# The last attention takes in its own tokens, batch by batch, on stacks shared with the attention before

### Which function is being tuned?

```python
x = x + tanh(g_xattn[2]) * _L2_xattn_ref(layernorm(x), ctx, ctx, Wq, Wk, Wv, Wp, bp)   # roped
x = x + tanh(g_ffn[2])   * _L2_ffn_ref(layernorm(x), W1, b1, W2, b2, Wr, br)           # first FFN
x = x + tanh(g_xattn[3]) * _L3_xattn_ref(layernorm(x), ctx, ctx, W_proj, b_proj)       # banded
x = x + tanh(g_ffn[3])   * _L3_ffn_ref(layernorm(x), router_w, up_w, down_w)

def _L2_ffn_ref(x, W1, b1, W2, b2, Wr, br):
    logits = x @ Wr + br
    idx, gates = argmax(logits), max(softmax(logits))
    # each token: gate * (gelu(x @ W1[idx] + b1[idx]) @ W2[idx] + b2[idx])

def _L3_xattn_ref(q, k, v, W_proj, b_proj):      # 16 heads of 8 features
    scores = where(abs(i - j) > 64, -inf, qh @ kh.T * scale)
    return softmax(scores) @ vh @ W_proj.T + b_proj
```

### What does the change do?

The gathers, the update of x and the normalisation leave the first FFN. They are put into the banded attention, for one batch (two tiles) at a time: batches 0 to 2 ahead of its loop over units, batches 3 to 7 inside the loop. The banded attention uses the stacks of the roped one, whose unused query rows are still zero; so the clears of the stacks go, and one transfer writes the rows of ones of the key stack, one more per unit the zero rows of the query stack. So that the query stack keeps its zeros, the first FFN holds the low half of its W1 in place of W1 and the high half in the key stack. The table of sorted tiles, its constants and PE's reads of it move to the end of the roped attention.

```diff
 # roped_attention
+                pe.wait_ge(expert_ready, 1)
+                R.own_expert = [pe.value_load(R.ex[0:1, i:i + 1], min_val=0, max_val=E - 1) for i in range(SORTED_TILES)]
...
-        w1h, w1l = (x[:, 1:3].rearrange("p r h n -> p (r h n)") for x in (QS, KS))
+        w1h, w1l = KS[:, 1:3].rearrange("p r h n -> p (r h n)"), w2["W1"].bitcast(F32R)
...
+                chain(v.tensor_copy(R.total[:], MISC[:, S + TPB * E:S + (TPB + 1) * E]))
+                (the table, 17 small operations, as before in first_ffn)
 # first_ffn
-                pe.wait_ge(expert_ready, 1)
-                own_expert = [pe.value_load(ex[0:1, i:i + 1], min_val=0, max_val=E - 1) for i in range(NTL)]
+                own_expert = R.own_expert
...
-                for s in range(2):
-                    g.wait_ge(y_stored[s], 16 * ((NG + 1 - s) // 2))
-                for q in range(NC):
-                    for t in range(CH * q, CH * (q + 1)):
-                        g.indirect_dma_start(rows[:, t, :], None, c.rows_out, ...)
-                    if q >= 1:
-                        rstd_of(q - 1)
-                rstd_of(NC - 1)
 # banded_attention(c, L, w, gate, next_loads, stacks=None, arrive=None); GpSimd
+                    for s, count in arrive.stored:
+                        g.wait_ge(s, count)
+                    for i in range(4):
+                        gather(i)
+                    rstd_in(0)
+                    gather(4)
+                    gather(5)
+                    rstd_in(1)
+                    for i in range(6, NT):
+                        gather(i)
+                        if i == 8:
+                            rstd_in(2)
...
+                        if arrive and h == 4 and t % 2 == 0 and (t + 6) // 2 < B:
+                            rstd_in((t + 6) // 2)
+                        if arrive and h == 6 and t % 2 == 1 and (t + 5) // 2 < B:
+                            add_bias((t + 5) // 2)
 # VectorE
+                def update_in(b):
+                    v.wait_ge(rows_back[b], 16 * TPB)
+                    for t in range(TPB):
+                        i = TPB * b + t
+                        v.scalar_tensor_tensor(c.x[:, i, :], rows[:, i, :], arrive.gate[:, i:i + 1], c.x[:, i, :], ALU.mult,
+                                               ALU.add).then_inc(x_added, 1)
+                    v.wait_ge(x_added, TPB * (b + 1))
+                    (bn_stats and bn_aggr of the two tiles)
+                def normalise_in(b):
+                    v.wait_ge(in_mv, TPB * (b + 1))
+                    v.wait_ge(in_rstd, 2 * (b + 1))
+                    need(v, in_turned, b)
+                    (tensor_scalar of the two tiles)
+                    v.memset(va[:], 1.0).then_inc(zeroed, 1)
+                    update_in(0)
+                    normalise_in(0)
+                    update_in(1)
+                    normalise_in(1)
...
-                        if t == 0 and h in (3, 6):
-                            v.memset(KS[:, 2 + h // 3].bitcast(F32), 1.0).then_inc(k_cleared, 1)
+                        if t == 0 and h in (3, 6) and not stacks:
+                            clear_k(2 + h // 3)
+                        if arrive and h == 2 and even and (t + 6) // 2 < B:
+                            update_in((t + 6) // 2)
+                        if arrive and h == 3 and not even and (t + 5) // 2 < B:
+                            normalise_in((t + 5) // 2)
 # SyncE
-                    if u >= RING:
+                    if stacks or u >= RING:
                         sp.dma_start(QS[SHIFT_ROW:SHIFT_ROW + 2, r, :, :].bitcast(F32),
                                      c.zrow[0:2, :].unsqueeze(1).broadcast_to([2, HU, S])).then_inc(stacked[u % RING], 16)
 # PE, two transposes a batch, and ScalarE, one copy a batch
+                        if arrive and h == 5 and not even and (t + 5) // 2 < B:
+                            turn_in((t + 5) // 2)
```

More of the change, by code:

```diff
@@ L204, in banded_attention @@
     SHIFT_ROW = 3 * DH
-    stack_loads = lambda u: 16 * sum(7 if n >= RING else 6 for n in range(u % RING, u + 1, RING))
+    stack_loads = lambda u: 16 * sum(7 if stacks or n >= RING else 6 for n in range(u % RING, u + 1, RING))
     pre = f"L{L}_"
@@ L219, in banded_attention @@
     ct_in, stacked = [ct_in0, ct_in1], [sem(f"stacked{r}") for r in range(RING)]
+    if arrive:
+        rows_back = [sem(f"rows_back{b}") for b in range(B)]
+        ones_in, x_added, in_stats, in_mv, in_rstd, in_normed, in_turned, in_ready = (
+            sem(n) for n in ("shift_ones_loaded", "rows_added", "in_stats", "in_mv", "in_rstd", "in_normed", "in_turned",
+                             "in_ready"))
     with ExitStack() as own:
@@ L223, in banded_attention @@
         parts = sb("parts", [P, 2, 4, S], F32R)
-        QS = sb("q_stack", [P, RING, HU, S], F32R)
-        KS = sb("k_stack", [P, RING, HU, S], F32R)
+        QS, KS = stacks or (sb(n, [P, RING, HU, S], F32R) for n in ("q_stack", "k_stack"))
+        if arrive:
+            rows = sb("rows", [P, NT, D])
+            in_st, in_mvs = sb("in_st", [P, TPB, 6]), sb("in_mvs", [P, TPB, 2])
+            in_ve, in_rs = sb("in_ve", [P, TPB]), sb("in_rs", [P, TPB])
+            in_xn = sb("in_xn", [P, TPB, D])
         q_cleared, k_cleared = sem("q_stack_cleared"), sem("k_stack_cleared")
@@ L254, in stack @@
                     need(sp, t_ready, (u - RING + 1) * HU)
-                    if u < RING:
+                    if u < RING and not stacks:
                         sp.wait_ge(q_cleared, u + 1)
@@ L275, in _ @@
                 load_ctx(1)
+                if arrive:
+                    both = KS[SHIFT_ROW:SHIFT_ROW + 2].rearrange("p r h (a n) -> p (r h a) n", n=P)
+                    sp.dma_start(both.bitcast(F32), c.ones[0:2, :].unsqueeze(1).broadcast_to([2, RING * HU * TPB, P])).then_inc(
+                        ones_in, 16)
                 stack(0)
@@ L320, in scores @@
                         pe.wait_ge(stacked[u % RING], stack_loads(u))
+                        if arrive and u == 0:
+                            pe.wait_ge(ones_in, 16)
                     masked = not masked_by_max(h)
@@ L392, in turn_ln, with turn_in @@
                     m.then_inc(xT_ready, 1)
+                def turn_in(b):
+                    pe.wait_ge(in_normed, TPB * (b + 1))
+                    if b >= 3:
+                        need(pe, resid, (2 * b - 10) // 2 + 1)
+                    need(pe, in_ready, b)
+                    for t in range(TPB):
+                        m = pe.transpose(TOK[:, t * P:(t + 1) * P], in_xn[:, t, :], c.ident[:])
+                    m.then_inc(in_turned, 1)
                 for s, all_loads in w["loaded"]:
                     pe.wait_ge(s, all_loads)
+                if arrive:
+                    turn_in(0)
                 project_qk(0)
                 project_v(0)
+                if arrive:
+                    turn_in(1)
                 project_qk(1)
@@ L424, in _ @@
                                 project_qk((t + 3) // 2)
+                        if arrive and h == 5 and t == 0:
+                            turn_in(2)
+                        if arrive and h == 5 and not even and (t + 5) // 2 < B:
+                            turn_in((t + 5) // 2)
                         if h == 6 and even and 0 <= b4 < B:
@@ L465, in copy_ln, with copy_in @@
                              TOK).then_inc(xnT_ready, 1)
+                def copy_in(b):
+                    act.wait_ge(in_turned, b + 1)
+                    act.copy(c.xnT[:, batch(b), :].rearrange("p t n -> p (t n)"), TOK).then_inc(in_ready, 1)
                 for s, all_loads in w["loaded"]:
@@ L469, in _ @@
                 for b in range(2):
+                    if arrive:
+                        copy_in(b)
                     split_q_high(b)
@@ L485, in _ @@
                             copy_normed(b4)
+                        if arrive and h == 6 and t == 0:
+                            copy_in(2)
+                        if arrive and h == 6 and not even and (t + 5) // 2 < B:
+                            copy_in((t + 5) // 2)
                         if T:
@@ L494, in _, with gather, rstd_in, add_bias @@
             def _(g):
[L495 to L499, removed]
+                def gather(i):
+                    g.indirect_dma_start(rows[:, i, :], None, c.rows_out, bass.IndirectOffsetOnAxis(arrive.out_slot[:, i:i + 1], 0),
+                                         bounds_check=SORTED_TILES * P - 1, oob_is_err=False).then_inc(rows_back[i // TPB], 16)
+                def rstd_in(b):
+                    g.wait_ge(in_mv, TPB * (b + 1))
+                    need(g, in_normed, TPB * b)
+                    g.tensor_scalar(in_ve[:], in_mvs[:, :, 1], LN_EPS, None, ALU.add).then_inc(in_rstd, 1)
+                    g.wait_ge(in_rstd, 2 * b + 1)
+                    g.tensor_tensor(in_rs[:], in_ve[:], c.mhalf[:, 0:TPB], ALU.pow).then_inc(in_rstd, 1)
+                def add_bias(b):
+                    if arrive:
```

(150 more changed lines are left out.)

112 lines of the change are left out of this document (23 added, 89 removed).

### What does the profiler show before the change?

One profiled execution on the slowest core, in us unless ns is written; L12 is line 12 of the kernel. 1 busy time (PEld: TensorE's weight loads), 2 busy tenths in 40 slices (PEclk: granted clock), 3 DMA queues, 4 the chain that ended last, 5 costly groups with the idle time before them and its releaser, 6 DMA issues. The chain is left out here.

```text
span 1549.2 us, 28848 instructions
## 1 busy us (share of the span) xinstructions
PE 1274.1 (82%) x9084; PEld 1034.3 (67%) x9084; DVE 1041.4 (67%) x3224; ACT 794.4 (51%) x1946; POOL 595.8 (38%) x975
## 2 busy tenths in 40 slices
PE   3899788995899999999555888854915999779998
PEld 2677555995688888887343666634914777558887
DVE  5788553455677887776686777843335788478776
ACT  1456542201678877776450544542301556458886
POOL 6477610001344544443334001126054677712222
PEclk9999888997899999999675999986955999789999
DMA  3554010001800000000004652202115653043110
GB/s 76 104 69 58 8 65 1 1 1 39 238 5 5 5 5 2 1 2 1 0 1 56 102 88 46 37 14 44 34 33 72 116 86 40 1 63 68 42 62 14
DMA packets 67946, 66.04 MB, mean 43 GB/s; under 512 B 8757, under 2 KB 55622, under 8 KB 67798
## 3 DMA queue, kind: packets, MB, share of 16 engines
q1 hardware_dynamic: 66038, 60.60, 20.8%
q0 software_dynamic: 1760, 3.61, 1.1%
HBM read 31.36 MB, written 12.58 MB: 28 GB/s over the span
## 5 line engine op out<-in xcount | busy, mean ns | idle before, releaser
L2719 POOL TENSOR_SCALAR L_pn<-L_pn,L_rs 128x256 f32<-128x256 f32 x128 | 138.7, 1084 | 191.9 <-DVE L_rs L2741 189.3
L449 ACT ACTIVATE L_pt<-bank 128x384 f32<-128x384 f32 x256 | 122.2, 491 | 72.0 <-PE bank L336 70.6
L513 POOL TENSOR_SCALAR_AFFINE_SELECT L_pt<-L_pt 128x254 f32<-128x254 f32 x256 | 104.9, 410 | 94.3 <-ACT L_pt L449 93.2
L2675 ACT ACTIVATE L_pn<-bank,L_nm 128x256 f32<-128x256 f32 x256 | 119.3, 473 | 23.3 <-DVE L_nm L2764 23.3
L325 PE MATMUL bank<-L_k_stack,L_q_stack 128*128 128x192 f32 x512 | 123.6, 331 | 5.0 <-DVE L_mx L574 5.0
L2143 DVE TENSOR_TENSOR F_hl<-F_hs,F_hh 128x512 fp32r<-128x512 f32 x128 | 101.9, 822 | 36.4 <-ACT F_hh L2080 36.4
L336 PE MATMUL bank<-L_q_stack,L_k_stack 128*128 128x192 f32 x512 | 100.5, 282 | 6.6 <-DMA L_q_stack<-L_sh 6.4
L519 POOL TENSOR_SCALAR_AFFINE_SELECT L_pt<-L_pt 128x254 f32<-128x254 f32 x256 | 104.9, 410 | 0.0
L1105 DVE TENSOR_REDUCE L_mx<-bank 128x2 f32<-128x512 f32 x128 | 85.1, 680 | 27.4 <-PE bank L815 26.8
L2764 DVE TENSOR_REDUCE L_nm<-bank 128x2 f32<-128x512 f32 x128 | 87.6, 685 | 20.0 <-PE bank L2551 18.7
L325 PEld LDWEIGHTS bank<-L_k_stack,L_q_stack 128*128 128x128 f32 x512 | 92.2, 211 | 10.2 <-DVE L_mx L574 7.4
(11 more groups left out here) (460 smaller groups left out, 3724.1 us busy)
## 6 DMA issues: line engine op xcount, KB each, us to landing
L_q_stack<-L_parts SPq DMA_DIRECT2D x144, 64.0 KB
L_k_stack<-L_parts SPq DMA_DIRECT2D x144, 64.0 KB
expert_rows<-zrow SPq DMA_DIRECT2D x8, 1024.0 KB, 9.9
F_gb<-gate_rows SPq DMA_DIRECT2D x32, 256.0 KB, 3.7
L_ct<-in_ctxT SPq DMA_DIRECT2D x32, 128.0 KB, 4.7
place_middle<-in_F_W SPq DMA_DIRECT2D x16, 256.0 KB, 5.4
place_last<-in_F_W SPq DMA_DIRECT2D x16, 256.0 KB, 5.7
place_first<-in_F_W SPq DMA_DIRECT2D x9, 256.0 KB
```

Of the source, the lines that this page charges most:

```text
L449: act.activation(pt[:, n % PR, :, :], src, ACT.Exp, scale=scale).then_inc(p_ready, 1)
L513: g.affine_select(out=far, in_=far, compare_op=ALU.is_ge, fill=0.0, base=-1, pattern=[[WINDOW, TPB], [-1, P - 1]], channel_multiplier=1).t ...
L2675: act.activation(pn[:, n % 4, t, :], NPS[n % 2][:, t * S:(t + 1) * S], ACT.Exp, bias=nm[:, n % 4, t:t + 1], accum_out=sm[:, n % 4, t:t + 1 ...
L2719: g.tensor_scalar(pn[:, n % 4, 0, :], pn[:, n % 4, 0, :], rs[:, n % 4, 0:1], None, ALU.mult).then_inc(norm0_ready, 1)
```

### What were the times without the change?

| | before |
|---|---|
| median of 3 runs (lowest to highest) | 1550.95 us (1548.17 to 1554.73) |
| profiled execution, time / span | 1550.96 / 1549.2 us |
| PE, VectorE, ScalarE, GpSimd busy | 82%, 67%, 51%, 38% of the span |
| roped attention: last VectorE operation (the expert totals) | starts at 1041.96 us |
| first FFN: first operation | starts at 1047.30 us |
| first FFN: the last product of PE before the gathers | starts at 1125.36 us |
| banded attention: first operation | starts at 1162.71 us |

### Did it help?

The kernel now needs 0.9% less time.

The kernel with the change takes 1536.12 us (median of 5 runs, 1534.19 to 1539.74) against 1552.05 us before (5 runs, 1548.17 to 1554.73): ratio 0.991, 95% interval 0.9888 to 0.9932. The profiled executions have spans of 1549.2 us before and 1534.2 us after, 15.0 us apart.

A forecast was written before the change was run, and what follows sets the result against it. Only latency was taken to bound the stretch from the first FFN's last product to the banded attention's first scores; -26.5 + 2 + 3 = -21.5 us gave 1529.5 us, 8 times in 10 between 1522 and 1538.

The forecast's parts named there:

- the overlap: Between first gather and first projection: projection waits for one batch alone, starting near 1138 us, 27 us earlier.
- what is paid back: Costs set against the earlier scores: 2 us for later gathers and 3 us net in the banded loop.
- one more transfer: From stacking to first scores in the banded attention: the 13.0 us of before plus one transfer of 0.65 us.
- The first FFN's start: PE's 23 moved loads hold the roped block open until 1059 us; the first transpose comes about 2 us later.
- The gathers' landing: Ahead of the first projection: two gathers, 1.3 us apart, land some 2.6 us after issue.
- The loop: Banded attention: five batches charged 7 us, less about 4 us for two key clears gone: 3 us net.
- The last layer: The layer after the banded attention: the prediction has no term for it.
- The clock (the way to a slower kernel): Banded attention's opening: clock at 0.50 until 1198 us despite earlier scores, about 1557 us; slower by over 0.5% given 0.02.

### Why was the prediction right in kind and a third too large?

The forecast was 1529.5 us, 21.5 us less; the two medians are 15.9 us apart, the two traces 15.0.

**The mechanism holds: the gain is the overlap.** Before, sixteen gathers, the update of x and the normalisation ran alone for 36.1 us between the first gather and the first projection. After, the projection waits for one batch and comes 10.1 us behind the first gather: 26.0 us. With all eight batches taken in ahead of the projection, but everything else as changed, that stretch was 34.4 us and the time 1557.74 us against 1555.81 before (ratio 1.0017, 1.0 to 1.0033). So the shared stacks and the merged block do not make the gain: in that kernel's trace they bring some 4 us, which the later gathers, the stacking and the last layer take back.

**The step that failed is what is paid back.** The forecast set 5.65 us against an overlap of 27.15: 2 us for later gathers, 0.65 for one more transfer, 3 net in the banded loop, and nothing in the last layer, for which it gave no reason. In the two traces 11.0 us are paid back:

| term | forecast, us | trace, us |
|---|---|---|
| gathers of results start later | +2 | +3.1 |
| first gather to first projection | -27.15 | -26.0 |
| first projection to first scores | +0.65 | +0.8 |
| banded loop | +3 | +4.9 |
| last layer | none | +2.2 |
| sum | -21.5 | -15.0 |

The last layer and the loop make up 4.1 of the 6.5 us that the forecast is off by. Each trace is one execution, so the split is less certain than the sum.

**The first FFN's start (right, undersized).** The forecast saw that 23 reads into PE's registers, 15.1 us, would hold the roped block open and cost 2 us. The first transpose came 2.2 us later. With the reads alone put back to the start of the first FFN the stretch from the totals to it fell from 24.9 to 20.6 us, 2.1 us less than before the change, and the time was 1531.11 us (ratio 0.9854, beside 0.991 for the change): the table was worth moving, the reads were not. The remaining 0.9 us lie between that transpose and the first gather of results (65.4 us for 64.5). They go with the reads too: with these put back that stretch was 64.4 us. From 1070 to 1074 us the granted clock was 0.95 before and 0.52 after the change, half of full speed being the lower level of 1.2 GHz (busy time of PE, PEld, DVE, ACT, POOL, clock, transfers; before, then after):

```profile
1070.00:1074.00 4.00, 4.00 (x28) 3.57 (x26) 2.08 (x3) 1.92 (x4) 2.99 (x3) 0.95 0.20 52
1070.00:1074.00 4.00, 3.75 (x12) 2.60 (x12) 0.34 (x1) 1.18 (x2) 3.08 (x4) 0.52 0.18 45
```

That the later rise of the clock makes the 0.9 us is likely, but no run separates the two. The Trainium skill's page DMA: Bandwidth & Descriptors (Latency and other measured facts) gives a floor of some 600 ns for a `tensor_load`; the trace agrees, with 15.1 us for 23, 0.66 us each.

**The gathers' landing (mis-sized).** The forecast took 2.6 us for it, as before. The change sends 80 KB of ones into two partitions 1.2 us ahead of the first gather, and the second gather's rows were used 4.1 us after its start. With that transfer put behind the gathers it was 2.55 us and the projection came 8.5 us after the first gather instead of 10.1. With a second such transfer, the zero rows of the query stack as one piece of 80 KB, it was 7.5 us and 13.4 us. The forecast had counted the transfer of the ones nowhere.

**The loop (right in kind).** Five batches were charged 7 us, less 4 us for the key clears that go. With the take-in left out of the loop (batches 3 to 7 gathered, but neither added nor normalised) the stretch from the first scores to the last layer fell from 167.3 to 160.4 us, and PE's wait for the maxima of the odd heads from 5.8 to 0.7 us: VectorE's bursts hold PE's score banks. In all five kernels that take in batches in the loop this wait is 5.8 to 6.9 us, in the two that do not 0.7 and 0.9. The clears were worth less than forecast: before 162.4 us, without clears and without take-in 159.9 to 160.4, so 2 to 2.5 us, though those kernels differ from the one before in more than the clears. The other four kernels with the same take-in took 163.4 to 164.8 us, so 4.9 us is at the high end; by those the net is +1.0 to +2.4, under the forecast of 3, and near it only because both the charge of 7 (3.0 to 4.9 there) and the 4 for the clears were too large. The trace of the change stands apart from those four in two ways: PE waits 4.5 us for the shift rows where they have 0.7 to 2.1, and its clock falls back twice early in the loop where theirs falls once. Why, no run shows.

**The last layer (missing).** It was taken to be untouched, and was 2.2 us longer. Its first GpSimd work, the split of weights, starts 4.03 us after the layer's first cast instead of 2.91, as GpSimd first clears the attention's semaphores, 56 now for 40, some 70 ns each (1.12 us by 16); VectorE's gates come 22.0 instead of 20.9 us after that cast. With the clears moved behind the splits the first split came 0.06 us and the gates 19.9 us after it. The other 1.1 us were not traced to a cause: the same code took 208.8 to 210.8 us in five other runs, 0.2 to 2.2 us more than the one trace of before.

**The clock (the way to a slower kernel) did not bite.** The forecast's rival was a clock that rises no earlier than before, and a time of 1557 us. That figure does not follow from its own terms: 23 us at half speed lose about 11.5 us, which makes some 1541 us, and the rest is not worked out. The clock stood at 0.50 until about 1200 us before, 22 us after the first scores, and until about 1169 us after, 13 us after them. PE was busy for 3.8 and 3.6 us of the 4 us that end at or contain the rise (two lines of before, then four of after, by the columns above):

```profile
1196.00:1200.00 4.00, 3.77 (x18) 3.38 (x18) 2.99 (x13) 2.89 (x5) 0.42 (x1) 0.50 0.91 104
1200.00:1204.00 4.00, 3.81 (x35) 3.36 (x37) 3.82 (x16) 2.64 (x6) 3.53 (x10) 0.98 0.50 128
...
1166.00:1170.00 4.00, 3.56 (x15) 3.02 (x14) 3.49 (x16) 0.00 (x0) 0.73 (x1) 0.57 0.56 82
1170.00:1174.00 4.00, 2.44 (x14) 1.98 (x14) 2.62 (x13) 2.22 (x4) 0.00 (x0) 1.00 0.56 92
1174.00:1178.00 4.00, 2.44 (x14) 2.29 (x15) 1.90 (x8) 0.98 (x2) 1.19 (x3) 0.78 0.97 156
...
1186.00:1190.00 4.00, 4.00 (x30) 3.46 (x32) 3.42 (x16) 1.92 (x4) 2.46 (x7) 0.57 0.68 136
```

It fell back, though, to 0.78 and 0.57 in single stretches of 4 us up to 1190 us, around PE's two waits of over 2 us for the shift rows.

### What carries over to other kernels?

A stage that runs alone between two others, and whose product is used piece by piece, is worth the whole of its length less its first piece, before what is paid back elsewhere: here 26 of 36 us, of which 15 are left at the end. What is then put into a loop should be priced at what it adds to the length of that loop, by the waits of the engine that bounds it: here 0.6 to 1.5 us for each of five batches (3.0 to 7.4 us in all). What is moved ahead of a barrier should be priced at what the barrier then waits for. Look also at what a change adds without being part of it: more semaphores to clear, and a narrow transfer ahead of the first gathers.

### What did the runs show of the hardware that was not expected?

- A transfer of 80 KB into only two partitions held up the gathers issued after it: rows were used 2.55 us after the second gather's start with none ahead, 4.1 us with one, 7.5 us with two. In all three kernels two context loads of 128 KB each, into all 128 partitions, were also issued ahead of the gathers. Whether it is the two partitions or something else in these transfers that does it, no run separates. The Trainium skill's page DMA: Bandwidth & Descriptors (Why a DMA increments its semaphore by 16 and not by 1) says that a transfer runs on the largest number of engines, up to 16, that divides the slowest dimension of both its sides, which would be two here; no run shows which engines they were.
- A clear of a semaphore by GpSimd costs about 70 ns, and 56 of them ahead of a layer's first work 4 us.
